# Maxima between two heads' score products, banks of V products emptied at once, feed forward without GpSimd

### What is the reference?

```python
Q, K, V = x @ Wq.T, x @ Wk.T, x @ Wv.T            # (B, S, 16, 64)
rel_idx = clip(pos[None, :] - pos[:, None], -32, 32) + 32
scores = einsum('bihd,bjhd->bhij', Q, K) / 8 + einsum('bihd,ijd->bhij', Q, rel_k_emb[rel_idx]) / 8
attn = softmax(scores, axis=-1)
ctx = einsum('bhij,bjhd->bihd', attn, V) + einsum('bhij,ijd->bihd', attn, rel_v_emb[rel_idx])
x = layernorm(x + ctx @ Wo.T + b_o)

def act_quant(x):                                  # per row
    scale = 127.0 / clip(max(abs(x), axis=-1), 1e-05)
    return clip(round(x * scale), -128, 127) / scale
h = act_quant(x) @ ternary(w1).T                   # ternary: round(w / mean|w|) in -1..1, times mean|w|
h = silu(depthwise_conv1d(h, conv_w) + conv_b)     # 3 taps along the sequence
x = layernorm(x + act_quant(h) @ ternary(w2).T)
```

### What was edited?

In attention, the unit of maxima (pe_p1) moves between the two heads' score products of a step. The copy of the second row pair of maxima goes from VectorE to ScalarE, which makes both, with the two heads' halves changed over. The two V banks are emptied when a pass is complete: ScalarE takes the logarithm of the sums of both before the exponentials of step 3, VectorE copies the products to a tile (avs), and the reciprocal and the multiplication (now over all 128 partitions at once) come at steps 4 and 6. The V products are then made three steps back in every step, without the pairs at steps 5 and 6. The exponentials of the band are cut in four (E_STEPS) and the last relative product moves from step 12 to 15 (F_STEPS). In feed forward, the multiplication by the scale is VectorE's for all tiles, with the scale read from the PSUM bank; the quantised groups are made two at a time in the first four groups of the next block, the second half of the second linear begins in its last four, and the last normalisation goes to ScalarE. Output stores of block 2 are issued after all weight loads.

```diff
@@ -25,6 +25,8 @@
 FSLOT = 8 * 128 * LP
 SB_BYTES = 212832
 W_PB = 13
+F_STEPS = (9, 10, 12, 15)
+E_STEPS = (0, 2, 6, 7)
 NPT = 16
 
 
...
@@ -263,16 +264,9 @@
     def av_items(self, g):
 
         n, i = g // 16, g % 16
-        out = []
-        if i == 5 and n < NP:
-            out = [16 * n, 16 * n + 1]
-        elif i == 6 and n < NP:
-            out = [16 * n + 2, 16 * n + 3]
-        elif i >= 7 and n < NP:
-            out = [g - 3]
-        elif i <= 2 and n:
-            out = [g - 3]
-        return out
+        if i >= 3:
+            return [g - 3] if n < NP else []
+        return [g - 3] if n else []
 
     def av_parts(self, b, u):
 
...
@@ -635,7 +626,8 @@
             if i == 0 and hp == 0:
                 e.wait_ge(s["vb_in%d" % (n % 2)], 64 * (n // 2 + 1))
             if i == 0 and n:
-                e.wait_ge(s["nrm"], 2 * n - 1 + hp)
+                e.wait_ge(s["ln"], 2 * n - 1 + hp)
+                e.wait_ge(s["cx"], 2 * n - 1 + hp)
             e.wait_ge(s["p2_act"], self.k_s[a, hp] + 1)
             pt = (2 * a + hp) % NPT * 512
             for j, (t0, t1, slot) in enumerate(self.av_parts(b, u)):
...
@@ -682,11 +674,11 @@
         for g in range(NG + 3):
             if g < NG:
                 self.pe_s2(e, g, 0)
-                self.pe_s2(e, g, 1)
                 if g + LEAD < NG:
                     self.pe_p1(e, g + LEAD)
+                self.pe_s2(e, g, 1)
                 if self.f_at(g):
-                    self.pe_f(e, g // 16 + 3, g % 16 - 9)
+                    self.pe_f(e, g // 16 + 3, F_STEPS.index(g % 16))
                 if self.m_at(g):
                     self.pe_m(e, g // 16 + 1)
                 if self.w_at(g):
...
@@ -715,8 +707,9 @@
     def act_m(self, e, m):
         s, k = self.sem, self.k_m[m]
         e.wait_ge(s["p2"], k + 1)
-        q = self.qmt(m, 1)
-        e.activation(self.qm[0:2, q:q + 512], self.p2(k)[0:2, :], AF.Copy).then_inc(s["p2_act"], 1)
+        q = self.qmt(m, 0)
+        e.activation(self.qm[64:66, q:q + 512], self.p2(k)[64:66, :], AF.Copy)
+        e.activation(self.qm[0:2, q + 512:q + 1024], self.p2(k)[0:2, :], AF.Copy).then_inc(s["p2_act"], 1)
 
     def act_exp(self, e, g, hp):
         s, k, x = self.sem, self.k_s[g, hp], 2 * g + hp
...
@@ -725,24 +718,30 @@
         e.wait_ge(s["p2"], k + 1)
         e.activation(self.pt[:, x % NPT * 512:x % NPT * 512 + 512], self.p2(k), AF.Exp).then_inc(s["p2_act"], 1)
 
-    def act_e(self, e, n, hp):
-
-        s = self.sem
-        if hp == 0 and n >= 2:
+    def act_e(self, e, n, q):
+
+        s = self.sem
+        if q == 0 and n >= 2:
             e.wait_ge(s["u_out"], 32 * (n - 1))
-        e.wait_ge(s["eb"], 2 * n + hp + 1)
-        o = (n % 2 * 2 + hp) * 4 * WIN
-        e.activation(self.pw[:, o:o + 4 * WIN], self.sraw[:, o:o + 4 * WIN], AF.Exp).then_inc(s["pw"], 1)
-
-    def act_norm(self, e, n, hp):
+        e.wait_ge(s["eb"], 2 * n + q // 2 + 1)
+        o = (n % 2 * 8 + 2 * q) * WIN
+        e.activation(self.pw[:, o:o + 2 * WIN], self.sraw[:, o:o + 2 * WIN], AF.Exp).then_inc(s["pw"], 1)
+
+    def act_ln(self, e, n, hp):
+
         s = self.sem
         c, d = slice(64 - 64 * hp, 128 - 64 * hp), slice(64 * hp, 64 * hp + 64)
         e.wait_ge(s["ctx"], 2 * n + hp + 1)
         if n:
-            e.wait_ge(s["nrm"], 2 * n - 1 + hp)
-        e.activation(self.lnt[c, :], self.av(hp)[c, :], AF.Ln).then_inc(s["ln"], 1)
-        e.wait_ge(s["ln"], 2 * n + hp + 1)
-        e.activation(self.rc[d, :], self.lnt[c, :], AF.Exp, scale=-1.0).then_inc(s["rc"], 1)
+            e.wait_ge(s["rc"], n)
+        e.activation(self.lnt[d, :], self.av(hp)[c, :], AF.Ln).then_inc(s["ln"], 1)
+
+    def act_rc(self, e, n):
+        s = self.sem
+        if n:
+            e.wait_ge(s["nrm"], n)
+        e.wait_ge(s["ln"], 2 * n + 2)
+        e.activation(self.rc[:, :], self.lnt[:, :], AF.Exp, scale=-1.0).then_inc(s["rc"], 1)
 
     def act_abs(self, e, i):
         s = self.sem
...
@@ -758,19 +757,20 @@
         self.act_m(e, 0)
         for g in range(NG):
             n, i = g // 16, g % 16
+            if i == 3 and n:
+                self.act_ln(e, n - 1, 0)
+                self.act_ln(e, n - 1, 1)
             self.act_exp(e, g, 0)
-            if i == 3 and n:
-                self.act_norm(e, n - 1, 0)
             self.act_exp(e, g, 1)
-            w = self.abs_tile(g - 3)
+            if i == 4 and n:
+                self.act_rc(e, n - 1)
+            w = self.abs_tile(g - 4)
             if w is not None and w % 2 == 0:
                 self.act_abs(e, w)
-            if i == 3 and n:
-                self.act_norm(e, n - 1, 1)
             if self.f_at(g):
-                self.act_f(e, n + 3, i - 9)
-            if i in (6, 8):
-                self.act_e(e, n, i // 2 - 3)
+                self.act_f(e, n + 3, F_STEPS.index(i))
+            if i in E_STEPS:
+                self.act_e(e, n, E_STEPS.index(i))
             if self.m_at(g):
                 self.act_m(e, n + 1)
             if self.w_at(g):
...
@@ -823,18 +824,21 @@
         e.wait_ge(s["mm"], 3 * m + 2)
         e.tensor_sub(bass.AP(self.mcol, 1, [[512, 128], [64, 8]]), self.nm[:, :], hi).then_inc(s["mm"], 1)
 
-    def dve_mrow(self, e, m):
-        s, k = self.sem, self.k_m[m]
-        e.wait_ge(s["p2"], k + 1)
-        q = self.qmt(m, 0)
-        e.tensor_copy(self.qm[64:66, q:q + 512], self.p2(k)[64:66, :]).then_inc(s["m_dve"], 1)
-
-    def dve_normalise(self, e, n, hp):
+    def dve_ctx(self, e, n, hp):
+
         s = self.sem
         d = slice(64 * hp, 64 * hp + 64)
-        e.wait_ge(s["rc"], 2 * n + hp + 1)
+        if n and hp == 0:
+            e.wait_ge(s["nrm"], n)
+        e.wait_ge(s["ctx"], 2 * n + hp + 1)
+        e.tensor_copy(self.avs[d, :], self.av(hp)[d, :]).then_inc(s["cx"], 1)
+
+    def dve_normalise(self, e, n):
+        s = self.sem
+        e.wait_ge(s["rc"], n + 1)
+        e.wait_ge(s["cx"], 2 * n + 2)
         q0 = (n % 8) * S + (n // 8) * 512
-        e.tensor_mul(self.qt[d, q0:q0 + 512], self.av(hp)[d, :], self.rc[d, :]).then_inc(s["nrm"], 1)
+        e.tensor_mul(self.qt[:, q0:q0 + 512], self.avs[:, :], self.rc[:, :]).then_inc(s["nrm"], 1)
 
     def dve_abs(self, e, i):
         s = self.sem
...
@@ -856,24 +860,22 @@
             self.dve_max(e, g)
             self.dve_v(e, 22 + 2 * (g - 16))
             self.dve_v(e, 23 + 2 * (g - 16))
-            if g == 17:
-                self.dve_mrow(e, 0)
         self.dve_v(e, 30)
         self.dve_v(e, 31)
         for g in range(NG):
             n, i = g // 16, g % 16
-            if i == 14 and n + 1 < NP:
-                self.dve_mrow(e, n + 1)
+            if i == 3 and n:
+                self.dve_ctx(e, n - 1, 0)
+                self.dve_ctx(e, n - 1, 1)
             if g + LEAD in (24 * 16, 25 * 16):
                 self.dve_edge(e, (g + LEAD) // 16, 3, 160)
             if g + LEAD < NG:
                 self.dve_max(e, g + LEAD)
                 if (g + LEAD) % 16 == 15:
                     self.dve_m(e, (g + LEAD) // 16)
-            if i == 4 and n:
-                self.dve_normalise(e, n - 1, 0)
-                self.dve_normalise(e, n - 1, 1)
-            w = self.abs_tile(g - 3)
+            if i == 6 and n:
+                self.dve_normalise(e, n - 1)
+            w = self.abs_tile(g - 4)
             if w is not None and w % 2 == 1:
                 self.dve_abs(e, w)
             if g == 16 * W_PB + 6:
...
@@ -1225,15 +1228,15 @@
             if b == 4:
                 e.wait_ge(s["f1"], 4 * HC)
                 self.sp_y(e, 3)
-            for q in range(16 * (b - 1) + 6, 16 * (b - 1) + 11):
+            for q in range(16 * (b - 1) + 6, 16 * (b - 1) + 10):
                 self.sp_w2(e, q)
-            if b >= 2:
+            if b >= 2 and b < 4:
                 self.sp_out(e, b - 2)
-                if b < 4:
-                    self.sp_y(e, b - 1)
-            for q in range(16 * (b - 1) + 11, 16 * b + 6):
+                self.sp_y(e, b - 1)
+            for q in range(16 * (b - 1) + 10, 16 * b + 6):
                 if q < 64:
                     self.sp_w2(e, q)
+        self.sp_out(e, 2)
         self.sp_out(e, 3)
         for tl in range(4):
             e.wait_ge(s["out%d" % tl], 64)
...
@@ -1302,18 +1305,19 @@
         m.then_inc(s["hal_ps"], 1)
         for b in range(4):
             for j in range(8):
-                if b and j == 7:
-                    self.pe_f2(e, b - 1, 0, 7)
                 for c in range(4):
                     self.pe_f1(e, b * HC + 4 * j + c)
-                if b and j < 7:
-                    self.pe_f2(e, b - 1, 0, j)
-            for j in range(8):
+                if b and j < 4:
+                    self.pe_f2(e, b - 1, 0, 2 * j)
+                    self.pe_f2(e, b - 1, 0, 2 * j + 1)
+                elif b:
+                    self.pe_f2(e, b - 1, 1, j - 4)
+            for j in range(4, 8):
                 if b:
                     self.pe_f2(e, b - 1, 1, j)
```

(123 more changed lines are left out.)

### What did one profiled run look like?

How to read it: one execution, slowest core, us unless ns; L and a number is a source line. 1 busy time by engine, 2 the same in 40 slices (tenths; PEclk the granted TensorE clock), 3 DMA queues, 4 the chain that set the end, 5 groups by cost and what they waited for, 6 DMA issues and landing times.

```text
span 2167.3 us, 31357 instructions; the slowest of 8 cores (2143.8 to 2167.3 us)
## 1 busy us (share of the span) xinstructions
PE 1679.3 (77%) x8450; PEld 752.2 (35%) x8450; DVE 1478.6 (68%) x1968; ACT 1037.4 (48%) x1681; POOL 646.3 (30%) x551
## 2 busy tenths in 40 slices
PE   4999677777788888888888887653756888888876
PEld 1434333333333343443443433222222333333332
DVE  7238677767677777777777772886557677676693
ACT  0100367667677777777777765000542524425400
POOL 3001011111111266666666631221006032060070
PEclk9999899989998999999999998875978999999998
DMA  9947677867766588888878745544000010310323
GB/s 153 205 126 188 184 161 166 160 177 144 181 164 178 125 197 179 187 204 193 181 198 196 174 113 129 183 145 160 1 1 10 21 49 20 98 44 20 108 86 102
DMA packets 268110, 287.93 MB, mean 133 GB/s; under 512 B 168809, under 2 KB 213866, under 8 KB 267434
## 3 DMA queue, kind: packets, MB, share of 16 engines
q1 hardware_dynamic: 237866, 239.79, 43.2%
q0 software_dynamic: 30080, 46.15, 11.2%
HBM read 200.59 MB, written 76.09 MB: 128 GB/s over the span
## 4 chain that ended last, share of the span: by engine, by line
PE 47%; DVE 19%; issue 12%; ACT 9%; DMA 8%; SPq 2%; POOL 1%; DVEq 0%; ACTq 0%; POOLq 0%
PE pss L620 9%; PE pss L600 7%; PE pss L1247 5%; PE pss L1266 5%; PE psm L643 4%; PE psc L643 4%; DVE xq L1471 3%; DMA wst<-w_in 3%; PE pss L433 3%; DVE mxc L797 3%; ACT pt L726 2%; DMA u_d<-pw 2%; ACT h L1335 2%; ACT hab L1399 2%; SPq L1048 1%
## 5 line engine op out<-in xcount | busy, mean ns | idle before, releaser
L726 ACT ACTIVATE pt<-pss 128x512 bf16<-128x512 f32 x1024 | 565.1, 597 | 269.1 <-PE pss L620 154.2
L797 DVE TENSOR_REDUCE mxc<-pss 128x1 f32<-128x1024 f32 x512 | 619.3, 1218 | 87.0 <-PE pss L600 84.4
L620 PE MATMUL pss<-qm,kb 128*128 128x512 bf16 x1024 | 375.4, 392 | 172.7 <-ACT pt L726 90.9
L1247 PE MATMUL pss<-xqt,w1q 128*128 128x512 bf16 x1024 | 264.2, 417 | 106.9 <-DVE h L1383 106.9
L600 PE MATMUL pss<-kb,qm 128*128 128x512 bf16 x1024 | 329.3, 393 | 1.2 <-DVE mxc L797 1.0
L1433 POOL TENSOR_TENSOR h<-h,s2c 128x1024 f32<-128x1024 f32 x56 | 150.3, 2720 | 473.0 <-ACT s2c L1424 473.0
L1328 ACT ACTIVATE h<-pss,cb,cw 128x512 f32<-128x512 f32 x128 | 98.9, 779 | 288.6 <-PE pss L1247 274.2
L620 PEld LDWEIGHTS pss<-qm,kb 128*128 128x128 bf16 x1024 | 100.3, 99 | 382.9 <-issue 342.3
L1266 PE MATMUL pss<-w2s,xq 128*128 128x512 fp8e4 x768 | 216.6, 392 | 19.4 <-DVE xq L1471 9.1
L796 DVE COPY sraw<-pss 128x192 f32<-128x192 f32 (+1 forms) x288 | 95.2, 330 | 183.6 <-PE pss L605 101.3
L643 PE MATMUL psc<-pt,vb 128*128 128x512 bf16 (+3 forms) x696 | 208.3, 346 | 11.0 <-DMA vb<-v_d 8.5
(11 more groups left out here) (160 smaller groups left out, 2300.0 us busy)
## 6 DMA issues: line engine op xcount, KB each, us to landing
wst<-w_in SPq DMA_DIRECT2D x128, 512.0 KB, 6.0
kb<-k_d SPq DMA_DIRECT2D x64, 256.0 KB, 4.3
w2s<-w2q_d SPq DMA_DIRECT2D x64, 256.0 KB, 2.7
f_d<-fbuf POOLq DMA_DIRECT2D x64, 192.0 KB, 4.8
cbuf<-f_d POOLq DMA_DIRECT2D x64, 192.0 KB, 4.7
u_d<-pw SPq DMA_DIRECT2D x64, 192.0 KB, 5.1
xr<-x_in SPq DMA_DIRECT2D x16, 512.0 KB, 3.8
x_d<-xr SPq DMA_DIRECT2D x16, 512.0 KB, 2.6
```

Source lines behind the costliest of these rows:

```text
L620: x = e.matmul(o, self.kb[:, kt:kt + 128], self.qm[:, q:q + 512], start=True, stop=not near)
L726: e.activation(self.pt[:, x % NPT * 512:x % NPT * 512 + 512], self.p2(k), AF.Exp).then_inc(s["p2_act"], 1)
L797: e.reduce_max(self.mxc[:, c:c + 1], self.pss[g % 2][:, :], axis=AX).then_inc(s["mx"], 1)
L1247: m = e.matmul(self.f1bank(f), self.w1q[:, kc * DH + hc * 128: kc * DH + hc * 128 + 128], self.xqt[:, kc * S + b * 512: kc * S + b * 512 + ...
```

### How long did it take before?

| | before |
|---|---|
| median of 3 runs, us | 2168.81 |
| profiled execution, us (its span) | 2168.95 (2167.3) |
| granted TensorE clock of the 8 cores, mean share of full | 0.915 to 0.923 |
| attention, 240 to 1350 us: TensorE busy at 1000 to 1100 us | 85.19 of 100 us |
| the same stretch: VectorE, ScalarE, GpSimd busy | 73.87, 73.66, 68.32 us |
| feed forward, 1500 us to the end: TensorE busy at 1800 to 1900 us | 81.89 of 100 us |
| the same stretch: VectorE, ScalarE, GpSimd busy | 67.12, 50.09, 3.97 us |

### Did it help?

The kernel now needs 6.0% less time.

| | before | after |
|---|---|---|
| median, us (4 runs each, side by side) | 2166.65 | 2036.35 (2032.4 to 2042.45) |
| ratio, 95% interval | 1 | 0.940 (0.9365 to 0.9436) |
| span of the profiled execution, us | 2167.3 | 2030.7 |
| granted TensorE clock of the 8 cores | 0.915 to 0.923 | 0.936 to 0.944 |
| attention, first to last start of an exponential, mean of 8 cores, us | 1096.9 | 998.7 |

Time in the change's two stages fell by 98.1 us (attention) and 41.9 us (feed forward, from the first matrix product for the block borders to the span's end), both as means of the 8 cores. The way from the last exponential to the first product of the output projection became 5.0 us longer (9.5 and 14.5 us), and the mean span fell by 134.8 us (2152.5 to 2017.7). The medians, which go by the slowest core, fell by 130.3 us.

What follows compares the result with a forecast made beforehand. TensorE was taken to set attention's pace, GpSimd's multiplications to hold up feed forward. Attention's 58 us (1.8 us a pass) plus feed forward's 18 and 20 made 96, 86 kept: 2083 us, range 2040 to 2135.

Steps and rivals of the forecast that it cites:

- V banks emptied at once, even V products: Attention, TensorE's wait for ScalarE's exponentials: earlier emptied V banks and better spaced products give back some 0.8 us a pass.
- the spacing: Attention: better spacing of the two score products, counted with the earlier emptied V banks, together some 0.8 us a pass.
- copy on ScalarE: Attention, TensorE's wait for the copied maxima row: goes entirely as ScalarE does both copies, 1.55 us a pass.
- last relative product at step 15, not 12: Attention: GpSimd's added maxima come later and ScalarE may wait for them at step 0, about 0.5 us a pass lost.
- New waits usually appear: Whole kernel: of the 96 us summed, only 86 us were kept as the forecast gain.
- Feed forward, 38 us forecast: Feed forward: 18 us from three blocks and 20 us from the last block with the normalisation.
- each of three blocks where I had 6: Feed forward: with the scale ready about 4 us earlier, 6 us saved for each of three blocks, 18 us.
- 20.4 us where I had 20: Feed forward, last block: shorter paced roundings, weight load no longer queued behind output stores, and the normalisation, 20 us.
- VectorE's load did stay level: Feed forward: 29.3 us of multiplications and roundings against 26.1 us, less 3 us of normalising given to ScalarE.
- 0.60 us for a rounding while GpSimd is quiet: Feed forward, VectorE: a rounding takes 1.39 us on average, 0.60 us with GpSimd quiet; 16 roundings afterwards take 9.7 us.

### Why was the forecast wrong?

I forecast 2083 us, with 2040 to 2135 as range; the kernel took 2036.35 us, 130 us less than before where I had 86. The direction was right, the sizes were not. In attention two of them were badly wrong in opposite directions, one by 91 and one by 56 us, and that the forecast still came within 47 us is the luck of their signs.

**Main cause.** The kernel became 6% faster mainly because the V banks are emptied at once and the V products are spread evenly over a pass. With this part alone changed, the kernel before went to 0.950 of its time, 108 us, and its attention stage lost 116.5 us; with this part alone undone, the changed kernel became 85 us slower. Before, TensorE had no V products at steps 3 and 4 of a pass, just when ScalarE had 2.43 us of logarithms and reciprocals between its exponentials, and stood still for 1.50 + 0.93 us at steps 4 and 5 (one pass of the trace); then, at steps 5 and 6, it made V products in pairs and ScalarE stood still for 2.45 us. In the even order TensorE has V products at every step, also while ScalarE is late. Copying the banks out at once and the even order weren't run apart: the copy is what frees the banks early enough for it.

**The attention sum, term by term**, in us a pass (there are 32):

| term | forecast | measured |
|---|---|---|
| V banks emptied at once, even V products (with the spacing in the forecast) | 0.8 | 3.6 (116.5 us) |
| copy on ScalarE; spacing; band exponentials in quarters | 1.55 for the copy | 1.7 for all (53.4 us) |
| last relative product at step 15, not 12 | -0.5 | -2.2 (71.7 us) |
| sum | 1.8 (58 us) | 3.1 (98 us) |

The measured column is a chain of four kernels by their attention stage, as means of 8 cores: before 1096.9, with the V part 980.4, with everything but the move of the relative products 927.0, with everything 998.7 us. It depends on the order: the V part is worth 116.5 us added to the kernel before, and 71.7 us when it alone is undone in the changed one.

- *The spacing and the emptied V banks would give back some 0.8 us a pass of TensorE's wait for exponentials.* This is the step that failed. The profile row had 38.9 us in 15 passes, 2.6 us a pass, and I took a third of it without looking which steps of the pass it stood at. With the V part alone it went from 71.6 to 7.5 us between 300 and 1200 us: nearly all of it. One pass of the kernel before in order of time showed the cause already, two stalls of TensorE and a ScalarE that idled later in the same pass.
- *The rest of the V part's gain.* 116.5 us is more than the 2.4 us a pass of stalls (78 us). The mean granted clock between 300 and 1100 us rose from 0.95 to 0.98 as the stalls went; 3% of a pass of 34 us is 1 us, an estimate of most of what remains. Its share wasn't isolated.
- *The copy's 1.55 us a pass goes entirely, because ScalarE makes both.* The wait was real and it did go, but two parts of the change each remove it. With the copy given back to VectorE the changed kernel took 7 us more, with intervals that overlap and attention no longer; with the relative product at step 12 in both, the copy cost 1 us (0.9089 against 0.9085). With the unit of maxima put back instead, and ScalarE copying, the time was the same (0.9391 against 0.940). So neither part, when it alone is undone, costs the 50 us of this term. Most likely the unit of maxima, now ahead of the second product, fills the wait whoever copies; the 1.7 us a pass of the table belong to both together with the band exponentials. What the spacing is worth with the copy on VectorE and nothing else changed wasn't run.
- *The shift of the last relative product costs 0.5 us a pass.* I had the mechanism right (GpSimd sends the products off before it adds the maxima, so ScalarE finds the band late at step 0) and its size wrong by four times: moving it back made the kernel 68 us faster. I priced the wait of one engine. It reaches TensorE (1.80 us in one pass of the trace), it delays the skewed products (19.9 us of waits against 6.0), and the granted clock between 300 and 1100 us is 0.99 with it and 1.00 without. The change moved the first band exponential too, from step 6 to step 0. In that pass GpSimd's additions were done at 1021.95 us, at about step 1, so with the exponential still at step 6 ScalarE's wait would be gone by this trace; no run shows what the late product costs then.
- *New waits usually appear, so 86 and not 96 us.* The one that came, ScalarE's at step 0, was in the sum already, so the margin of 10 us only moved the forecast away from the result.

**Feed forward, 38 us forecast, 41.9 us measured (mean of 8 cores).** Here the sizes came out close. From the first scale product of the first block to the last of the fourth the time fell from 437.5 to 415.7 us, 7.3 us for each of three blocks where I had 6; from there to the end from 97.6 to 77.2 us, 20.4 us where I had 20. No run took the parts of this stage's change apart (the multiplications on VectorE, the order of the groups, the normalisation on ScalarE, the later stores), so which of them gave what is argued from the profile and not shown. VectorE's load did stay level: 29.0 us for 16 multiplications and 16 roundings against 26.1 us, with 3 us of normalising gone. One number was misread: 0.60 us for a rounding while GpSimd is quiet came from a merged piece of the chain (1.21 us for two, cut off by what followed). The 34 roundings of the kernel before that ran while GpSimd was quiet took 0.64 to 0.69 us, and all 64 of the changed kernel take 0.68 to 0.69, so that 16 x 1.39 us became 10.9 and not 9.7 us. The Trainium skill, "SBUF — State Buffer", section "Who interferes with whom", says that VectorE and GpSimd share one pair of ports as an exclusive lock, and that a VectorE operation with two inputs in SBUF, or a tensor_scalar in its two-port mode, contends there with GpSimd. The traces agree: beside GpSimd's multiplications a rounding took 1.65 to 2.91 us and a multiplication with both inputs in SBUF up to 3.37 us; with GpSimd quiet and the scale read from PSUM they took 0.68 and 1.21 us at almost no spread.

### What carries over to other kernels?

Don't take a share of a group's idle time: find the steps of the loop at which it stands, and look whether the engine that caused it idles some steps later. If it does, the two engines' work is unevenly placed, and an even order can give back nearly the whole wait (here 64 of 71.6 us); an accumulator that is copied out at once, and normalised later, is what makes the even order possible.

When two parts of a change may each end the same wait, price it once. And moving work to a later step in an in-order queue is to be priced at what stands behind it in the other queues, here GpSimd's additions, the skew behind one small product and a consumer that the same change asks for earlier: that edit of one line was worth 68 us.

### What did the runs show of the hardware?

- TensorE's granted clock can fall right after stalls that are each under 2 us. In one pass of the kernel before it was 1.00 from 1025 to 1029 us, in which TensorE stalled for 1.50 and 0.93 us, then 0.50 from 1029.3 to 1032.5 us (1.2 instead of 2.4 GHz), where a score product took 0.59 instead of 0.38 us, and 1.00 again from 1032.8 us.
- Over 300 to 1100 us of the profiled cores the mean granted clock was 0.95 in the kernel before, 0.98 with the V banks alone changed, 0.99 in the changed kernel and 1.00 with its relative product back at step 12. TensorE's wait for exponentials and for VectorE's copy together went 111.1, 62.4, 57.7 and 14.8 us (300 to 1200 us). The two go together here; the kernels differ in other waits too, with single ones of up to 4.1 us before and 4.0 us in the changed kernel, so what each wait costs in clock wasn't isolated.
- GpSimd's help had nearly no effect. Its 14 multiplications a block (37.1 us of its time) saved VectorE 14 x 1.21 = 16.9 us of work and cost it 16 x 0.71 = 11.3 us in slower roundings and 2 x 1.09 = 2.2 us in its own two multiplications: 3.4 us less work for VectorE in a block of some 150 us.
